# When GpSimd scales and shifts a finished group, and when VectorE adds it to its input, in the second of two graph networks

**Profiler page.** The page is one execution under the profiler, slowest core; times in us unless marked ns, Lnnn a source line. Parts: engine busy times, 40 slices in busy tenths (PEclk is TensorE's granted clock), DMA queues, the critical chain, the costliest instruction groups (busy, mean ns, idle before and its releaser), DMA issues.

```text
span 1739.7 us, 37447 instructions
## 1 busy us (share of the span) xinstructions
PE 1725.4 (99%) x11800; PEld 1713.0 (98%) x11800; DVE 1437.8 (83%) x3941; ACT 1023.2 (59%) x2158; POOL 733.0 (42%) x929
## 2 busy tenths in 40 slices
PE   9999999999999999999999999999999999999997
PEld 8999999999999999999999999999999999999997
DVE  7888888888888888888878888888888888888886
ACT  5555555566555655565665566655566565656554
POOL 4655566655566555668712221122212122221221
PEclk9999999999999999999999999999999999999998
DMA  5110111111111111121222101222012220112201
GB/s 205 61 42 30 60 51 57 42 47 44 51 57 60 42 30 60 51 98 43 72 65 64 61 29 45 66 64 66 24 45 66 63 66 24 53 58 66 63 24 36
DMA packets 82279, 98.16 MB, mean 56 GB/s; under 512 B 5200, under 2 KB 80592, under 8 KB 82256
## 3 DMA queue, kind: packets, MB, share of 16 engines
q1 hardware_dynamic: 81392, 96.43, 17.5%
q10 hardware_dynamic: 864, 1.44, 0.2%
HBM read 72.69 MB, written 25.17 MB: 56 GB/s over the span
## 4 chain that ended last, share of the span: by engine, by line
PE 97%; DVE 1%; POOL 1%; issue 0%; ACT 0%; DMA 0%; POOLq 0%; DVEq 0%
PE n_ps_w L71 11%; PE n_ps_w L81 11%; PE n_ps_w L76 11%; PE n_ps_wh L71 8%; PE n_ps_wh L76 8%; PE n_ps_wh L1048 8%; PE n_ps_ctx L76 4%; PE n_ps_ctx L81 4%; PE n_ps_lin L76 4%; PE n_ps_lin L81 4%; PE n_ps_lin L71 4%; PE n_ps_ctx L71 4%; PE n_ps_u L1069 3%; PE n_ps_u L1070 3%; PE n_ps_u L1071 3%; PE n_ps_u L357 3%
## 5 line engine op out<-in xcount | busy, mean ns | idle before, releaser
L563 POOL TENSOR_TENSOR n_proj_lo<-n_proj,n_proj_hi 128x384 fp32r<-128x384 f32 x256 | 262.9, 1030 | 59.7 <-ACT n_proj_hi L481 59.4
L1243 POOL TENSOR_TENSOR n_c_sigma<-n_c_var,n_half 128x2 f32<-128x2 f32 x64 | 44.9, 701 | 561.8 <-DVE n_c_var L1354 561.8
L71 PE MATMUL n_ps_w<-n_w_hi,hT_halves 128*128 128x384 f32 x1152 | 271.0, 343 | 0.3 <-DVE n_w_lo L800 0.3
L81 PE MATMUL n_ps_w<-n_w_lo,hT_halves 128*128 128x384 f32 x1152 | 262.2, 335 | 0.0
L76 PE MATMUL n_ps_w<-n_w_hi,hT_halves 128*128 128x384 f32 x1152 | 262.1, 335 | 0.0
L481 ACT ACTIVATE n_proj_hi<-n_proj 128x384 fp32r<-128x384 f32 x256 | 132.9, 519 | 163.5 <-DVE n_proj L743 162.4
L743 DVE TENSOR_TENSOR n_proj<-n_ps_w,row 128x384 f32<-128x384 f32 x256 | 141.9, 555 | 81.1 <-PE n_ps_w L81 76.0
L76 PEld LDWEIGHTS n_ps_w<-n_w_hi,hT_halves 128*128 128x128 f32 x1152 | 205.7, 188 | 0.0
L81 PEld LDWEIGHTS n_ps_w<-n_w_lo,hT_halves 128*128 128x128 f32 x1152 | 205.5, 188 | 0.0
L71 PEld LDWEIGHTS n_ps_w<-n_w_hi,hT_halves 128*128 128x128 f32 x1152 | 194.5, 189 | 0.5 <-issue 0.5
L1169 ACT ACTIVATE n_wh_hi<-n_ps_wh 128x512 fp32r<-128x512 f32 x192 | 113.6, 592 | 95.4 <-PE n_ps_wh L1048 95.1
(11 more groups left out here) (155 smaller groups left out, 4800.6 us busy)
## 6 DMA issues: line engine op xcount, KB each, us to landing
x_res<-x SPq DMA_DIRECT2D x64, 384.0 KB, 3.7
x_in<-x SPq DMA_DIRECT2D x63, 384.0 KB, 4.2
x<-x_out SPq DMA_DIRECT2D x32, 384.0 KB, 2.8
out<-x_out SPq DMA_DIRECT2D x31, 384.0 KB, 2.8
adj_in<-adj SPq DMA_DIRECT2D x64, 128.0 KB, 3.7
n_w_raw<-weights SPq DMA_DIRECT2D x8, 576.0 KB, 6.0
adjT<-adj_t SPq DMA_DIRECT2D x32, 128.0 KB, 2.4
w_raw<-weights SPq DMA_DIRECT2D x3, 576.0 KB, 11.5
```

Source lines behind the costliest of these rows:

```text
L71: pe.matmul(out, a_hi, b_hi, start=(i == 0), stop=False)
L81: last = pe.matmul(out, a_hi, b_lo, start=False, stop=(i == len(pairs) - 1))
L563: pool.tensor_tensor(proj_lo[:, b, m], proj[:, b, m], proj_hi[:, b, m].bitcast(F32), ALU.subtract).then_inc(proj_lo_ready, 1)
```

**Starting point.**

| what | value |
|---|---|
| median of three runs | 1741.53 us (1741.36 to 1742.23) |
| profiled execution, its own time / span of its trace | 1741.88 us / 1739.7 us |
| TensorE matmul busy | 1725.4 us, 99% |
| VectorE busy | 1437.8 us, 83% |
| ScalarE busy | 1023.2 us, 59% |
| GpSimd busy | 733.0 us, 42% |
| chain of waits that ended last | 97% TensorE |
| window 1200 to 1300 us (network two): TensorE, VectorE, GpSimd busy | 100.00, 81.65, 20.50 us |

**Task.**

```python
h = jnp.maximum(_layernorm(x, axis=-1), 0.0)
for l in range(2):
    m_left = jnp.einsum('bsh,oh->bso', h, W_left[l])
    m_right = jnp.einsum('bsh,oh->bso', h, W_right[l])
    u_left = jnp.einsum('bih,bjh->bij', h, m_left) / temper
    u_right = jnp.einsum('bih,bjh->bij', h, m_right) / temper
    u = u_left * adj_tri + u_left * diag_mask + u_right * jnp.swapaxes(adj_tri, 1, 2)
    delta_exp_u = jnp.exp(u) * adj
    attention = delta_exp_u / (jnp.sum(delta_exp_u, axis=2, keepdims=True) + 1e-10)
    h_lin = jnp.einsum('bsh,oh->bso', h, W_lin[l]) + b_lin[l]
    ctx = jnp.matmul(attention, h_lin)
    h = jax.nn.relu((ctx - mean(ctx)) / (std(ctx) + 1e-3) * ln_a[l] + ln_b[l])
x = x + h
```

**Patch.** In steps 3 and 4 GpSimd first waits for the low half of that step's masked exponentials (`dT_lo_ready`) and scales the group that the step before finished; then comes this step's `sigma`, and then the shift. Before, scale and shift both came after `sigma` in steps 2 and 3, as soon as the group was normalised. VectorE's `residual` moves from behind `context_shift` to behind `factor_low(.., 2)` and `linear_bias`, the end of the step. In the last turn the group of step 2 is handled as before.

```diff
@@ gpsimd
             def step(it, k, final=False):
+                if k in (3, 4) and not final:
+
+                    pool.wait_ge(dT_lo_ready, after(it, k, 1, 1))
+                    res_scale(it, k - 1)
                 sigma(it, k)
                 if k in (1, 2) and not final:
                     x_power(it, k + 1)
-                if k in (2, 3) and not (final and k == 3):
+                if k in (3, 4) and not final:
+                    res_shift(it, k - 1)
+                if k == 2 and final:
                     res_scale(it, k)
                     res_shift(it, k)
-                if k == 2 and final:
                     last_but_one_sum()
@@ vector
                 if k in (1, 2) and not final:
                     x_stats_of(it, k + 1)
-                if k in (3, 4):
-                    residual(it, k - 1)
                 if k in (0, 3, 4) and not last:
                     make_sides(it, group_of(k + 1))
                 if not last:
                     factor_low(it, k + 1, 2)
                     linear_bias(it, k + 1, 0)
+                if k in (3, 4):
+                    residual(it, k - 1)
                 if k in (1, 2) and not final:
                     x_shift_of(it, k + 1)
```

**Forecast.** TensorE was taken to bound network two. A loss of 6 us over 30 steps, less 2 us won, with a share for the race, made about +5 us: 1746.5 us, between 1739.3 and 1758.

**Effect.** Slower: a run takes 1.7% more time than it did.

| kernel | median of the runs | ratio to before, 95% interval |
|---|---|---|
| before | 1741.53 us | |
| changed | 1770.97 us (1770.77 to 1771.55) | 1.0168 (1.0158 to 1.0179) |

The account below looks back on a forecast made before the run.

Parts of the forecast that it names:

- TensorE is the bound, so a win can only be what it loses now, 1.5 to 2 us.: Network two's loop: ending GpSimd's hold on VectorE's sum of the two sides wins 0.1 us a turn, 1.5 to 2 us.
- The shift behind sigma holds VectorE's instruction for the context's shift, which ends 0.5 us late.: Step 3: VectorE's 0.16 us instruction for the context's shift falls into GpSimd's shift and ends about 0.5 us later.
- its 740 ns: Network one: time of a VectorE sum of 128x2 elements, cited as held while GpSimd runs an instruction.
- The scores lose 0.1 to 0.2 us from it.: Normalisation and the third factor's high and low half follow the late context's shift; the scores lose 0.1 to 0.2 us.
- Some 0.2 us in each of 30 steps, 6 us.: Total loss claimed for TensorE: some 0.2 us in each of 30 steps, 6 us, before the gain and the race.
- the 2 us won: The gain set against the 6 us loss: the removed wait of the context matmul, 1.5 to 2 us over 15 turns.
- The late residual and the late factor make the context wait 0.2 to 0.3 us more.: Masked scores come 0.6 to 0.8 us late against about 0.4 us of slack; TensorE waits another 0.2 to 0.3 us.
- The race of the scale with the second linear low half costs nothing or half a microsecond.: GpSimd's scale starts just when VectorE wants the second linear low half; it may cost nothing or half a microsecond.

**Why the prediction missed.**

The prediction was 1746.5 us, with 1739.3 to 1758 as the range and 54% for slower by over 0.2%; 1770.97 us was measured. The direction was right, the size was not: +5 us forecast, +29.4 us measured. The main cause of the measured time is that GpSimd's two shifts, which now start right behind sigma, each hold one of the small VectorE instructions that make the context's shift. It comes 1.31 us late in two of the four steps of a turn, and TensorE waits for what depends on it, 30.8 us in all. With the two shifts put behind the context's shift and nothing else altered, the time went from 1770.97 to 1739.74 us.

**TensorE is the bound, so a win can only be what it loses now, 1.5 to 2 us.** Right. In step 3 GpSimd's shift held VectorE's sum of the two sides for 1.06 us instead of 0.42, and the context waited 0.1 us. With that hold gone and no new one in the way (the shift put off until the context's shift is written) the kernel took 1739.74 us, 2.0 us less than the kernel before beside it (1741.77 us).

**The shift behind sigma holds VectorE's instruction for the context's shift, which ends 0.5 us late.** This step failed, and it is the main cause of the measured time. The mechanism was the right one, the size was not: 0.5 us late forecast, 1.31 us measured. GpSimd's shift is two instructions, one for each graph, and each held one small VectorE instruction: the sum of sigma and its constant took 0.90 us and the product for the shift 0.73 us, both 0.16 us before. That makes the 1.31 us, measured from sigma's start. The prediction counted one held instruction, because it took only those with two tensors in SBUF to be held; the sum has one and a constant. Putting only one of the two shifts behind the context's shift gave 1753.9 us. (The instruction of network one that the prediction took its 740 ns from, and called a sum, is a product of the same kind as the one held here.)

The Trainium skill, "SBUF — State Buffer", section "Who interferes with whom", names `tensor_scalar` among the operations that can enter a 2-port mode, when their operands meet its conditions, and so can contend with GpSimd, beside those with two SBUF inputs. This trace agrees: the float32 `tensor_scalar` of 128x2 took 0.90 us under GpSimd's shift.

**The scores lose 0.1 to 0.2 us from it.** Too small, mainly because the delay behind it was, and one place was left out. The chain of normalisation, third factor's high half and low half came late to the scores of step 3 and cost 0.95 us there. In step 4 TensorE waits at an earlier point: there the transposes read the normalised context, with only ScalarE's normalisation between, and that costs 1.15 us. Together 30.8 us of waits in 15 turns stand in the trace where six had been forecast for all causes. The 0.1 to 0.2 us were read from step 3, whose transposes read the other stream's input, and carried over to step 4. With one shift behind sigma the context's shift was 0.75 us late and steps 3 and 4 lost 0.40 and 0.57 us. On the line through these losses and the 0.95 and 1.15 us at 1.31 us late, an estimate for a delay of 0.5 us is 0.15 and 0.3 us, some 7 us in 15 turns: the figure for the scores of step 3 fits the delay that was forecast, and the rest of the loss comes from the longer delay.

**Some 0.2 us in each of 30 steps, 6 us.** The prediction's sum doesn't follow from its own terms: 0.1 to 0.2 us at the scores and another 0.2 to 0.3 us at the context make 9 to 15 us over 30 steps. Less the 2 us won that is still under half of the 29.4 us measured. And as the larger of the two terms did not come, the forecast of a slower kernel rests on the smaller one alone.

**The late residual and the late factor make the context wait 0.2 to 0.3 us more.** This step failed too: it did not happen in the changed kernel. With the residual back in its old place and all else as changed it took 1771.7 us against 1770.97 us: the late residual costs nothing there. Nor was that owed to the time that TensorE's other waits gave VectorE: in the kernel of 1739.74 us, which has none of them, TensorE did not wait for the late residual either. The residual in its late place does cost 11.4 us (1753.19 us against 1741.77) where the old order of GpSimd lets scale and shift run into it.

**The race of the scale with the second linear low half costs nothing or half a microsecond.** Nothing. VectorE started its low half at 1255.50, GpSimd its scale at 1255.60, and it was the scale that was held: 2.31 us for the two in place of 2.00 (at 1238.05 in the kernel before). GpSimd then still waited 1.79 us before sigma could start.

**What to carry to other kernels.**

Where GpSimd and VectorE work on SBUF at once, look at what VectorE runs right behind the point where GpSimd starts, instruction by instruction: here a GpSimd instruction of 1 us made a 0.16 us one into 0.7 to 0.9 us. It was the place on the chain and not the amount of work that counted: the same two shifts, some 0.8 us later, fell on a mask with slack behind it, and 31.2 us went away. When a delay is found, follow it to each consumer in every step of the loop, as steps that differ in what they read can meet it at different points.

**What the runs showed of the hardware.**

- A hold went by the instruction, and one GpSimd instruction held one of VectorE's: with two shifts back to back, 1.99 us together from 1260.35, the sum at 1260.49 came free at 1261.39, between the two, and so did not wait for both.
- Which instruction was held was not a matter of its size. Under the same shift a `tensor_scalar` and a `scalar_tensor_tensor` of 128x2 were held (0.90 and 0.73 us), a reciprocal of 128x2 was not (0.17 us; in step 4 it ran at 1275.84, just inside the second shift, which started at 1275.74). That it did not merely slip in at the start is shown by the reciprocals that ran well inside GpSimd's two scales, and took 0.16 us as elsewhere (164 ns in the mean); a `tensor_scalar` that reads PSUM was not held there either (0.16 us, 158 ns in the mean). Changed kernel, step 4:

```profile
1270.44 2.24 POOL L1251 TENSOR_TENSOR x_out<-ctx_o,row 128x384 f32<-128x384 f32 x2 [8.10 <-DVE n_dT_lo L1432]
...
1271.17 0.16 DVE L1348 RECIPROCAL n_inv_den<-n_den 128x1 f32<-128x1 f32 x1
1271.51 0.16 DVE L1345 TENSOR_SCALAR n_den<-n_ps_ctx 128x1 f32<-128x1 f32 x1 [0.17 <-PE n_ps_ctx L81]
```

- An instruction with one of its two tensor inputs in PSUM was not held: the low half of the hidden state, 128x768, took 0.96 us in the kernel before while GpSimd scaled and shifted (at 1239.22), and 0.96 us in the changed one with GpSimd idle (at 1251.03).
- Whoever started first held the other. Ahead of GpSimd by 0.1 us, VectorE's low half kept its 0.56 us and the two scales took 2.31 us. The Trainium skill, "SBUF — State Buffer", section "Who interferes with whom", says: "Issue order, not op shape, decides who blocks." The trace agrees for the pairs that contend at all: starting 0.14 us behind GpSimd's shift, VectorE's sum of two elements took 0.90 us.
